# Tiles' x by transposing DMA loads, and row numbers read ahead of a wait, in a routed feed-forward kernel

### What is the reference?

```python
xf = _layernorm(x).reshape(-1, h)                     # 2048 tokens x 128
scores = jax.nn.sigmoid(xf @ gate_w + bias)
top_scores, top_idx = jax.lax.top_k(scores, K)        # K = 2 of E = 8
top_scores = top_scores / (jnp.sum(top_scores, axis=-1, keepdims=True) + 1e-06)
w = jnp.zeros((T, E)).at[jnp.arange(T)[:, None], top_idx].add(top_scores)
up = jnp.einsum('th,ehi->tei', xf, up_w) + up_b       # i = 512
hact = jax.nn.gelu(up, approximate=False)
eo = jnp.einsum('tei,eih->teh', hact, down_w) + down_b
combined = jnp.einsum('teh,te->th', eo * 0.1, w)
shared = (gelu(xf @ sw_up + sb_up) @ sw_down + sb_down) * 0.1
out = shared + combined
out = out / (jnp.max(jnp.abs(out), axis=-1, keepdims=True) + 1e-06)
return x + out
```

### Which lines change?

SyncE loads each tile's 256 halves of a row with a transposing DMA, straight into `xT`, which now has ten homes; the place and the weight of each row come by a second small DMA. `turn` on TensorE and `keep_turned` on VectorE and ScalarE are gone, and the two PSUM banks with them from this use. `up` waits for the two loads. The row numbers of tiles 0 to 9 are read into registers before the wait for the scatters. GpSimd's scatter of a tile's second part waits for `up_done` instead of the turn of a later tile.

```diff
-        xT, at = within(arena_a, TILES * P, (SLOTS, HALVES * ET), F16)
-        x_row, at = within(arena_f, B * S, (ROW_HOMES, PARTS * (H + 2)))
-        x_row = x_row.rearrange("p k (n d) -> p k n d", n=PARTS)
+        xT, at = within(arena_f, B * S, (ROW_HOMES, HALVES * ET), F16)
+        place_and_weight, at = within(arena_f, at, (ROW_HOMES, PARTS, 2))
...
-            def load(j, k):
-                r, n = in_table(j), parts(j)
-                first = sp.value_load(tile_row[r:r + 1, 0:1], min_val=0, max_val=PAD_ROW + (PARTS - n) * P)
-                sp.dma_start(x_row[:, k, 0:n], sorted_dram.ap()[bass.ds(first, n * P), :].rearrange("(p n) d -> p n d", n=n)
-                             ).then_inc(x_row_in[k], 16)
+            sorted_halves = sorted_dram.ap().bitcast(F16)
+
+            def first_row_of(j):
+                r = in_table(j)
+                return sp.value_load(tile_row[r:r + 1, 0:1], min_val=0, max_val=PAD_ROW + (PARTS - parts(j)) * P)
+
+            def load(j, k, first):
+                n = parts(j)
+                halves_of_rows = sorted_halves[bass.ds(first, n * P), 0:HALVES * H]
+                sp.dma_start_transpose(xT[:, k, 0:HALVES * n * P].rearrange("p (c r) -> p c r", c=HALVES), halves_of_rows
+                                       ).then_inc(xT_in[k], 16)
+                sp.dma_start(place_and_weight[:, k, 0:n],
+                             sorted_dram.ap()[bass.ds(first, n * P), H:H + 2].rearrange("(n p) d -> p n d", n=n)
+                             ).then_inc(xT_in[k], 16)
...
             sp.wait_ge(table_ready, 2)
+            known = [first_row_of(j) for j in range(ROW_HOMES)]
             sp.wait_ge(early_scattered, 16 * TOP * EARLY_BATCHES * TPB)
...
-                load(j, j % ROW_HOMES)
+                load(j, j % ROW_HOMES, known[j] if j < ROW_HOMES else first_row_of(j))
...
-                    elif j + 2 * SLOTS < EXPERT_TILES and n:
-                        pool.wait_ge(xT_in_psum, j + 2 * SLOTS + 1)
+                    elif j + SLOTS < EXPERT_TILES and n:
+                        pool.wait_ge(up_done, HALVES * (j + SLOTS) + 2)
...
-            def keep_turned(j, k):
-                act.wait_ge(xT_in_psum, j + 1)
-                n = HALVES * parts(j) * P
-                act.activation(xT[:, k, 0:n], banks[XT_BANKS[k]][:, 0:n], ACT.Copy).then_inc(xT_by_act, 1)
...
-            def turn(j, k):
-
-                home = j % ROW_HOMES
-                pe.wait_ge(x_row_in[home], (j // ROW_HOMES + 1) * 16)
-                for half in range(HALVES):
-                    for n in range(parts(j)):
-                        at = (half * parts(j) + n) * P
-                        mm = pe.matmul(banks[XT_BANKS[k]][:, at:at + P],
-                                       x_row[:, home, n, half * H // 2:(half + 1) * H // 2].bitcast(F16), ident16[:],
-                                       start=True, stop=True)
-                mm.then_inc(xT_in_psum, 1)
...
             def up(j, k):
...
-                pe.wait_ge(xT_by_act if j % 2 else xT_by_dve, j // 2 + 1)
+                home = j % ROW_HOMES
+                pe.wait_ge(xT_in[home], (j // ROW_HOMES + 1) * 32)
```

More of the change, by code:

```diff
@@ L385, in build @@
         path_or_sum_by_pool = sem("path_or_sum_by_pool")
[L386 to L389, removed]
+        xT_in = [sem(f"xT_in{k}") for k in range(ROW_HOMES)]
         up_done = sem("up_done")
@@ L414, in build @@
         UP_BANK = 0
-        XT_BANKS = 4, 7
         S_DOWN_BANKS = 2, 3
@@ L424, in build @@
         LAST_BANK = 5
+        SECOND_GROUP_BANKS = 4, 7
         TERM_BANKS = 7, 4
@@ L503, in results_of @@
         def results_of(j, n):
-            bank = XT_BANKS if n and j >= BY_PARTS else Y_BANKS
+            bank = SECOND_GROUP_BANKS if n and j >= BY_PARTS else Y_BANKS
             return banks[bank[j % SLOTS]][:, n * H:(n + 1) * H]
@@ L795, in _ @@
                         pool.wait_ge(up_done, HALVES * (j + SLOTS) + 1)
-                    elif j + 2 * SLOTS < EXPERT_TILES and n:
-                        pool.wait_ge(xT_in_psum, j + 2 * SLOTS + 1)
-                    place_of = x_row[:, j % ROW_HOMES, n, H:H + 1].bitcast(U32)
+                    elif j + SLOTS < EXPERT_TILES and n:
+                        pool.wait_ge(up_done, HALVES * (j + SLOTS) + 2)
+                    place_of = place_and_weight[:, j % ROW_HOMES, n, 0:1].bitcast(U32)
                     pool.indirect_dma_start(
@@ L980, in y_copy @@
                     last = act.activation(y_row[:, j % Y_SLOTS, n], results_of(j, n),
-                                          ACT.Copy, scale=x_row[:, j % ROW_HOMES, n, H + 1:H + 2])
+                                          ACT.Copy, scale=place_and_weight[:, j % ROW_HOMES, n, 1:2])
                     if j >= BY_PARTS:
@@ L987, in _ @@
             shared()
-            keep_turned(1, 1)
             act.wait_ge(tile_bias_ready, NCH)
@@ L994, in _ @@
                     gelu(j, j % SLOTS)
-                if j + SLOTS < EXPERT_TILES and j % 2:
-                    keep_turned(j + SLOTS, j % SLOTS)
             for k in range(Y_SLOTS):
@@ L1194, in up @@
                         w = bass.ds(first + c * P, P)
-                        mm = three_passes(o, up_hi[:, w], up_lo[:, w], xT[:, k, 0:width], xT[:, k, width:2 * width],
+                        mm = three_passes(o, up_hi[:, w], up_lo[:, w], xT[:, home, 0:width], xT[:, home, width:2 * width],
                                           True, True)
@@ L1227, in _ @@
             shared()
-            for j in range(SLOTS):
-                turn(j, j)
             for j in range(EXPERT_TILES + SLOTS):
@@ L1236, in _ @@
                     up(j, j % SLOTS)
-                if j + SLOTS < EXPERT_TILES:
-                    turn(j + SLOTS, j % SLOTS)
             pe.wait_ge(gelu_done, EXPERT_TILES * HALVES)
@@ L1638, in _ @@
                 dve.wait_ge(tile_bias_ready, c + 1)
[L1640 to L1643, removed]
             def hid_halves(j, k):
@@ L1652, in hid_halves @@
                                       ).then_inc(hid_ready, 1)
-            keep_turned(0, 0)
             dve.wait_ge(bias_in, 16 * TILES)
@@ L1660, in _ @@
                 hid_halves(j, j % SLOTS)
-                if j + SLOTS < EXPERT_TILES and j % 2 == 0:
-                    keep_turned(j + SLOTS, j % SLOTS)
             def find_peak(b):
```

### What does the profiler show before the change?

The page is one execution under the profiler, slowest core; times in us unless marked ns, Lnnn a source line. Parts: engine busy times, 40 slices in busy tenths (PEclk is TensorE's granted clock), DMA queues, the critical chain, the costliest instruction groups (busy, mean ns, idle before and its releaser), DMA issues.

```text
span 254.5 us, 5236 instructions
## 1 busy us (share of the span) xinstructions
PE 162.1 (64%) x1237; PEld 104.4 (41%) x1238; DVE 189.8 (75%) x961; ACT 133.6 (53%) x329; POOL 103.9 (41%) x169
## 2 busy tenths in 40 slices
PE   1495009999200001475656977589999999999980
PEld 0241004443000001373322332258998888877630
DVE  2863599999992771698779999779879788782066
ACT  4535017995000403208997566737888877872031
POOL 8600022000000002371377887884776676676010
PEclk9999657999855555555557799889999999999998
DMA  6102699912403000000012144351423322110635
GB/s 187 42 1 95 86 173 335 282 24 44 85 3 74 22 0 1 3 3 29 24 52 73 42 138 165 97 137 47 136 87 81 88 86 65 35 35 23 208 125 165
DMA packets 34354, 21.61 MB, mean 85 GB/s; under 512 B 15055, under 2 KB 30377, under 8 KB 34325
## 3 DMA queue, kind: packets, MB, share of 16 engines
q1 hardware_dynamic: 31078, 15.71, 24.2%
q0 software_dynamic: 2272, 4.24, 5.0%
q10 hardware_dynamic: 975, 1.33, 1.5%
HBM read 12.10 MB, written 8.57 MB: 81 GB/s over the span
## 4 chain that ended last, share of the span: by engine, by line
DVE 42%; PE 37%; ACT 8%; issue 6%; DMA 4%; DVEq 1%; SPq 1%; ACTq 0%
PE bank L1129 9%; PE bank L1130 7%; PE bank L1131 7%; DVE arena_b L1330 6%; DVE arena_c L1321 5%; DVE arena_f L1325 4%; DVE arena_c L1322 3%; DVE arena_g L1561 3%; ACT x_sb L894 2%; DVE arena_f L1332 2%; PE bank L1026 2%; PE bank L1028 2%; PE bank L1062 2%; PE bank L1179 1%; PE bank L1253 1%
## 5 line engine op out<-in xcount | busy, mean ns | idle before, releaser
L799 POOL DMA_INDIRECT expert_dram<-arena_d,arena_f x39 | 40.4, 1037 | 20.8 <-issue 6.8
L1129 PE MATMUL bank<-arena_a,up_hi 128*128 128x256 f16 (+2 forms) x108 | 30.8, 292 | 8.8 <-ACT arena_g L943 3.7
L968 ACT ACTIVATE arena_f<-bank,tile_bias 128x256 f32<-128x256 f32 (+1 forms) x92 | 33.1, 445 | 5.6 <-PE bank L1131 5.2
L1130 PE MATMUL bank<-arena_a,up_hi 128*128 128x256 f16 (+2 forms) x108 | 30.6, 290 | 0.0
L1131 PE MATMUL bank<-arena_a,up_lo 128*128 128x256 f16 (+2 forms) x108 | 30.4, 288 | 0.0
L1651 DVE TENSOR_TENSOR arena_g<-arena_f,arena_d 128x512 f16<-128x512 f32 (+1 forms) x46 | 28.3, 615 | 1.6
L730 POOL COPY met_at<-arena_b 32x3 f16 (+1 forms) x26 | 4.0, 183 | 61.1 <-DVE arena_b L1390 56.6
L1129 PE MATMUL bank<-down_hi,arena_d 128*128 x156 | 27.9, 219 | 0.2 <-DVE arena_g L1651 0.2
L1062 PE MATMUL bank<-arena_b,minus_one 128*128 (+1 forms) x26 | 3.9, 184 | 37.6 <-issue 37.6
L1131 PE MATMUL bank<-down_hi,arena_g 128*128 x156 | 27.6, 219 | 0.0
L1130 PE MATMUL bank<-down_lo,arena_d 128*128 x156 | 27.6, 219 | 0.0
(11 more groups left out here) (287 smaller groups left out, 461.5 us busy)
## 6 DMA issues: line engine op xcount, KB each, us to landing
arena_f<-sorted_dram SPq DMA_DIRECT2D x16, 130.0 KB, 2.1
arena_d<-in_L_ffn_up_w SPq DMA_DIRECT2D x6, 256.0 KB, 4.8
arena_d<-in_L_ffn_down_w SPq DMA_DIRECT2D x5, 256.0 KB, 4.8
sorted_dram<-padding SPq DMA_DIRECT2D x9, 130.0 KB, 2.1
x_sb<-in_x SPq DMA_DIRECT2D x4, 256.0 KB, 4.5
arena_c<-row_and_place SPq DMA_DIRECT2D x4, 256.0 KB, 2.8
arena_b<-expert_dram SPq DMA_DIRECT2D x4, 256.0 KB, 4.9
arena_c<-expert_dram ACTq DMA_DIRECT2D x4, 256.0 KB, 5.5
```

The lines of the kernel that those rows point to most:

```text
L799: pool.indirect_dma_start(out=expert_dram.ap(), in_=y_row[:, j % Y_SLOTS, n, :], in_offset=None, out_offset=bass.IndirectOffsetOnAxis(ap=p ...
L968: last = act.activation(hid[:, k, m, cols], banks[UP_BANK + HALVES * k + m][:, cols], ACT.Gelu, bias=bias, scale=1.0 / WSCALE)
L1129: pe.matmul(o, a_hi, b_hi, start=start, stop=False)
L1130: pe.matmul(o, a_hi, b_lo, start=False, stop=False)
```

### What were the times without the change?

| what | value |
|---|---|
| time, median of 3 | 255.14 us (254.44 to 255.40) |
| the profiled execution's own time | 256.35 us |
| its span | 254.5 us |
| PE, PEld busy | 162.1 us (64%), 104.4 us (41%) |
| DVE busy | 189.8 us (75%) |
| ACT busy | 133.6 us (53%) |
| POOL busy | 103.9 us (41%) |
| mean DMA rate | 85 GB/s |
| chain that ended last | DVE 42%, PE 37%, ACT 8%, issue 6%, DMA 4% |

### What was predicted before the run?

The prediction took TensorE to set the pace in the expert tiles. From 255.1 us it took 3.5 for the turns and 1.5 at the start, and added 0.5 for the first tiles: 250.6 us, range 247 to 260 us.

### Faster or slower?

Run time went up by 0.9%.

The changed kernel takes 257.7 us (median of 10, 256.94 to 258.39) against 255.35 us for the kernel before (median of 10). The ratio is 1.009, 95% interval 1.0072 to 1.0108: 2.3 us slower. The profiled execution took 258.24 us, its span is 256.5 us against 254.5 us.

A forecast was written before the change was run, and what follows sets the result against it.

The forecast's parts named there:

- the side that had a chance of 0.3: Whole kernel: the outcome slower by over 0.5%, given a chance of 0.3.
- TensorE sets the pace: Expert tiles: TensorE busy 10.00 of 10 us at full clock, against 8.30 for VectorE and 8.29 for ScalarE.
- 78 turning matmuls less are worth 3.5 us: Expert tiles: 78 matmuls at 60 ns are 4.7 us of TensorE; three quarters counted, a gain of 3.5 us.
- The start gains 1.5 us: Start of expert tiles: bias spread needn't wait for tile 0's copy, so the first split starts about 1.5 us earlier.
- What is added is off the chain: Tile loads: added work stays off the chain if transposing loads are quick; plain ones land in 2.1 us, several tiles ahead.
- early row numbers help the first loads a little: First loads: row numbers known early were to help a little; no size of their own was given.
- 0.5 us for the first tiles: First tiles: some delay from transposing loads, which no profile row showed, put at 0.5 us of loss.
- transposing loads one after another at 3.0 us a tile, 260 us: Tile loads, strongest counter-case: 3.0 us exceeds a tile's 2.65, last loads arrive by 229 us, kernel takes 260 us.

### Why was the prediction wrong?

The forecast was 250.6 us, faster by 4.5; measured were 257.7 us, slower by 2.3 (ratio 1.009, 1.0072 to 1.0108). That lies inside the stated 247 to 260 us, on the side that had a chance of 0.3.

The main cause is SyncE, the engine that issues the loads. The ten row numbers are read one after another, 163.1 to 169.2 us, right in front of the first load and at a moment when the rows it waits for are as good as there. The first load goes out at 169.3 instead of 163.6 us, TensorE stands idle for 4.6 us and then runs its first tile and most of the second at 1.2 GHz (granted clock 0.57 in the 5 us behind, 19 matmuls at 0.21 instead of 0.11 us, about 2.0 us). The ten reads alone, added to the kernel before, made it 4.1 us slower by the ratio of 1.0161 (260.37 against 255.96 us). The Trainium skill, "DMA: Bandwidth & Descriptors", section "Latency and other measured facts", puts a floor of about 600 ns on a `tensor_load`. In the changed kernel's trace a row number costs 0.61 us in all, but the load instruction itself took 0.293 us in the median and 0.267 us at the least; the rest are register steps and a check.

Behind it stands a second limit of the same engine. A transposing load keeps SyncE for 1.2 us where a plain one of the kernel before takes 0.34 us, and the place and weight need a second DMA of 0.43 us. With its read a tile costs SyncE 2.6 us or more, as long as TensorE needed for one before, with its turns (2.65 us). Taking the early reads out therefore gave back only 1.4 us (256.27 us), with TensorE waiting for loads nine times, 6.0 us in all: the first load went out 6.5 us earlier, that of tile 10 only 1.2 us. Moving them to where SyncE is idle took 3.9 us off the changed kernel (253.84 us, 0.9926 of the kernel before, 0.9894 to 0.9957) and left 0.7 us of such waits in the profiled execution, the fastest of ten (252.06 us).

Point by point:

- *TensorE sets the pace, and 78 turning matmuls less are worth 3.5 us.* The direction was right, the size too large. With the turns gone and TensorE never short of x (plain loads, x unturned, 252.07 us) its unbroken chain ran from 172.06 to 228.68 us, 56.6 us, against 57.8 us from 173.86 to 231.62 us before: 1.1 us. 62 of the turns lay in that part, 3.4 us at 55 ns. Most of it came back as small gaps in TensorE's own issue: in a tile of 128 rows the first matmul of a chunk of `up` takes 0.12 to 0.22 us on the chain where it took 0.06. That reading of the gaps, and the 1.1 us, rest on one trace of each kernel alone. With the turns put back as extra work the time rose by 4.2 us (260.47 us), but they then also waited for loads, 4.1 us, so that run doesn't price the matmuls.
- *The start gains 1.5 us, since VectorE need not copy tile 0's turned x before it spreads the bias.* The gain is there when x comes in time: with plain loads the unbroken chain begins 1.8 us earlier, at 172.06 instead of 173.86 us. In the changed kernel it was lost, since x came last.
- *What is added is off the chain; early row numbers help the first loads a little; 0.5 us for the first tiles.* This is the step that failed. It counted DMA latency and not the time of the engine that issues: where it put 0.5 us, the reads' place in SyncE's order put 4.6 us in front of TensorE, and the clock 2.0 us. The page of the profile had shown reads and loads as light. But before, TensorE turned to the tiles at 168.4 us, 4.8 us behind the first load; with a plain load's landing of 2.1 us taken off, about 2.7 us were to spare (an estimate), so a first load 5.7 us later could not be hidden.
- *What could turn it the other way: transposing loads one after another at 3.0 us a tile, 260 us.* The pacing by loads was the right mechanism, and much of it came from issue. In the trace of the changed kernel it didn't bind: after its late start TensorE waited for no load any more, the ten numbers known beforehand having given SyncE a lead. 2.77 us a tile showed once the early reads were out, and the kernel then took 256.27 us, not 260.

The sum, from the chains of the two kernels: the tiles end 2.8 us later (234.41 against 231.62 us). The later start makes 4.6 us of that and the clock 2.0 us; the 3.8 us that are then left over for shorter work in the tiles, the start without copy and bias spread included, are the remainder and weren't measured by themselves. The spans differ by 2.0 us.

What stays open: how the price of the transposing loads, 4.2 us against plain ones by the medians, divides. The same plain loads with each row number read twice took 254.15 us, so 0.6 us more of SyncE per load alone accounts for about half of it, at a dose of 12.3 of the 15.0 us that the transposing loads add to SyncE's 22 steps; the landing of the transposition wasn't varied by itself.

### What carries over to other kernels?

Before moving small register reads ahead of a wait, look whether the engine is idle there: reads that stand between the end of one wait and the first load are on the chain at 0.6 us each, and the same reads a few microseconds earlier, in idle time, cost nothing that could be seen. When a DMA is swapped for another kind, count what the issuing engine spends per tile (read, each DMA's issue, register steps) and set it against the tile's time on the engine that sets the pace, as one does with bytes and landing. An engine that issues may stand in waits for half of a stage, as SyncE did before (23.8 of 48.4 us), and have almost none to spare after the swap (0.6 of 55.8 us). And a late start can cost more than its own length, because TensorE comes back at the lower clock.

### What did the runs show of the hardware?

- A transposing DMA of 256 rows by 256 halves keeps SyncE for 1.2 us (median 1.216), a plain DMA of the same bytes in the same loop for 0.575 us, and the old single load for 0.338 us. Where the traces give a landing, the transposing loads took a median of 3.2 us with the turns kept and 3.8 us with the reads in idle time, and the plain ones 2.1 us before and 2.6 us for the same bytes where each row number was read twice. The Trainium skill, "Advanced Engine Details and Errata", section "X-Bar Transpose (TRN2)", says that on this chip they are as fast as regular DMAs; for loads of 128 KB these runs show otherwise, both in issue and in landing.
- The landing of GpSimd's result scatters rose from a median of 2.8 us to 4.7 us in the changed kernel, but it was 4.9 us with plain loads too, so the transposition isn't needed for it. Which of the other differences does it was not tried. One that all of these kernels share is the small DMA of 8 bytes a row: between 160 and 235 us, 6634 packets were under 512 B with plain loads, against 1242 before.
- TensorE, busy for 0.45 of 5 us, came back with a granted clock of 0.57 over the next 5 us; in the kernel before, busy for 4.26 of those 5 us, it kept 1.00.
